# Two broadcast bias rows loaded behind element 4's inputs, and taken up three steps later on GpSimd

### Which function is being tuned?

```python
x = x + tanh(g_xattn[0]) * L0_xattn(ctx, ctx, layernorm(x))
x = x + tanh(g_ffn[0])   * L0_ffn(layernorm(x), ...)      # ... @ kernel + bias + LoRA; bias is [512]
x = x + tanh(g_xattn[1]) * L1_xattn(layernorm(x), ctx, ctx, ...)
x = x + tanh(g_ffn[1])   * L1_ffn(layernorm(x), ...)      # ... @ W_base.T + b_base + experts; b_base is [512]
```

### What does the change do?

In SyncE's list the two bias loads go from ahead of element 4's three loads to behind them. In GpSimd's list the scaling of the first bias row and its addition to element 0 go behind two layernorm scales and one key addition. Nothing is computed otherwise.

```diff
@@ SyncE @@
             load_x(3)
             load_context_turned(3)
             load_context(3)
-            sp.dma_start(gbias[:, 0], bias0.unsqueeze(0).to_broadcast([P, D])).then_inc(on["bias_in"], 16)
-            sp.dma_start(gbias[:, 1], b_base.unsqueeze(0).to_broadcast([P, D])).then_inc(on["bias_in"], 16)
             load_x(4)
             load_context_turned(4)
             load_context(4)
+            sp.dma_start(gbias[:, 0], bias0.unsqueeze(0).to_broadcast([P, D])).then_inc(on["bias_in"], 16)
+            sp.dma_start(gbias[:, 1], b_base.unsqueeze(0).to_broadcast([P, D])).then_inc(on["bias_in"], 16)
             sp.dma_start(wo_raw[:], wo).then_inc(on["wo_in"], 16)
             load_x(5)
@@ GpSimd @@
             w0_low(3)
             ln_scale(1, 0)
             ln_scale(0, 3)
-            bias_by_gate(0)
-            add_bias(1, 0)
             ln_scale(0, 4)
             ln_scale(1, 1)
             k_add(3)
+            bias_by_gate(0)
+            add_bias(1, 0)
             wq_low(0)
             add_bias(1, 1)
             ln_scale(1, 2)
```

### Where does the old version spend its time?

How to read it: one execution, slowest core, us unless ns; L and a number is a source line. 1 busy time by engine, 2 the same in 40 slices (tenths; PEclk the granted TensorE clock), 3 DMA queues, 4 the chain that set the end, 5 groups by cost and what they waited for, 6 DMA issues and landing times.

```text
span 237.8 us, 5110 instructions
## 1 busy us (share of the span) xinstructions
PE 227.3 (96%) x1658; PEld 167.4 (70%) x1658; DVE 192.7 (81%) x518; ACT 140.8 (59%) x313; POOL 132.9 (56%) x213
## 2 busy tenths in 40 slices
PE   7999979999999999999999999999988999999994
PEld 7886667878878867667567576666764757678883
DVE  6568599685778995998987999989799998784861
ACT  2779869674453258378278473793884269635420
POOL 5336799989998954623533428838630215755500
PEclk9999999999999999999999999999999999999999
DMA  6999899010000000000000000000010100101112
GB/s 216 382 430 367 229 394 386 4 44 0 3 0 1 3 0 3 1 3 1 0 4 0 0 3 3 1 0 4 0 47 0 41 6 1 48 0 44 44 47 88
DMA packets 6793, 16.93 MB, mean 71 GB/s; under 512 B 1008, under 2 KB 1008, under 8 KB 6000
## 3 DMA queue, kind: packets, MB, share of 16 engines
q1 hardware_dynamic: 6480, 16.60, 18.9%
q10 hardware_dynamic: 288, 0.01, 0.1%
HBM read 14.51 MB, written 2.10 MB: 70 GB/s over the span
## 4 chain that ended last, share of the span: by engine, by line
PE 70%; DVE 9%; POOL 6%; DMA 6%; issue 5%; SPq 2%; ACT 1%; ACTq 0%; POOLq 0%; DVEq 0%
PE bank L1552 37%; PE bank L1543 6%; PE bank L1694 6%; PE bank L1663 5%; PE bank L1681 5%; DMA PT<-in_lora_a 3%; PE bank L1708 3%; DMA gbias<-in_b_base 3%; DVE QM L1204 2%; PE bank L1614 2%; POOL rstd L413 2%; PE bank L1606 2%; PE bank L1686 2%; PE bank L1600 2%; PE bank L1568 1%
## 5 line engine op out<-in xcount | busy, mean ns | idle before, releaser
L716 ACT ACTIVATE PT<-bank 128x512 f32<-128x512 f32 x64 | 34.2, 598 | 27.8 <-PE bank L1686 27.8
L1184 DVE TENSOR_REDUCE NMHL<-bank 128x4 f32<-128x512 f32 x64 | 40.2, 679 | 2.7 <-PE bank L1663 2.2
L627 ACT ACTIVATE XN<-X,shift,rstd 128x512 f32<-128x512 f32 x32 | 26.0, 815 | 10.6 <-POOL shift L414 10.4
L1134 DVE SCALAR_TENSOR_TENSOR X<-bank,small,X 128x512 f32<-128x512 f32 x24 | 17.9, 744 | 12.2 <-PE bank L1552 12.0
L374 POOL TENSOR_TENSOR HT<-UT,HT 128x512 fp32r<-128x512 f32 x8 | 10.3, 1287 | 27.3 <-ACT HT L563 27.3
L425 POOL TENSOR_TENSOR X<-X,gbias 128x512 f32<-128x512 f32 x16 | 20.5, 1284 | 8.6 <-ACT XN L627 8.3
L1113 DVE BATCH_NORM_STATS2 stats<-X 128x6 f32<-128x512 f32 x32 | 21.9, 685 | 4.0 <-DMA X<-in_x 3.7
L1552 PE MATMUL bank<-wq_s,HT 128*128 128x512 f32 x96 | 24.6, 404 | 0.0
L1552 PE MATMUL bank<-wo_s,HT 128*128 128x512 f32 x96 | 24.4, 403 | 0.0
L1552 PE MATMUL bank<-w_s,H 128*128 128x512 f32 x96 | 24.3, 402 | 0.0
L1543 PEld LDWEIGHTS bank<-ident,XN 128*128 128x128 f32 x128 | 15.0, 141 | 10.4 <-issue 8.9
(11 more groups left out here) (150 smaller groups left out, 491.5 us busy)
## 6 DMA issues: line engine op xcount, KB each, us to landing
X<-in_x SPq DMA_DIRECT2D x8, 256.0 KB, 7.0
ct<-in_ctx_t SPq DMA_DIRECT2D x8, 256.0 KB, 7.0
C<-in_ctx SPq DMA_DIRECT2D x8, 256.0 KB, 5.4
out<-X SPq DMA_DIRECT2D x8, 256.0 KB, 2.0
PT<-in_lora_a SPq DMA_DIRECT2D x1, 1024.0 KB, 7.7
w_raw<-in_w SPq DMA_DIRECT2D x1, 1024.0 KB, 10.2
PT<-in_lora_b SPq DMA_DIRECT2D x1, 1024.0 KB, 12.1
wq_raw<-in_wq SPq DMA_DIRECT2D x1, 1024.0 KB, 13.9
```

Of the source, the lines that this page charges most:

```text
L627: act.activation(XN[:, n % XNBUF], X[:, s], ACT.Identity, bias=shift[:, layer, s], scale=rstd[:, layer, s]).then_inc(xn_ready[layer], 1)
L716: act.activation(PT[:, 2 * (n % TILES) + n // TILES], bank_of(f"S2_{s}_{n}")[:], ACT.Exp).then_inc(on["exp1_done"], 1)
L1134: dve.scalar_tensor_tensor(out=X[:, s], in0=y, scalar=scale, in1=X[:, s], op0=ALU.mult, op1=ALU.add).then_inc(resid_done[layer], 1)
L1184: dve.tensor_reduce(NMHL[:, s % 2, gp, :, 0, 2 * m:2 * m + 2].rearrange("p g r -> p r g"), bank_of(f"S1_{s}_{n}")[:].rearrange("p (r g t) ...
```

### How long did it take before?

| what | value |
|---|---|
| time, median of 3 runs | 238.66 us (238.58 to 239.71) |
| the profiled execution, its own time | 239.64 us |
| its span in the trace | 237.8 us |
| PE busy | 227.3 us, 96% |
| DVE busy | 192.7 us, 81% |
| ACT busy | 140.8 us, 59% |
| POOL busy | 132.9 us, 56% |
| POOL L425, the bias addition | 16 times, mean 1284 ns |
| granted TensorE clock | 9 tenths or more in all 40 slices |

### What was expected?

The prediction took TensorE to bound the whole span, with the chain of waits through GpSimd from about 28 to 50 us. It added 1.6 us of GpSimd's delay: 238.7 + 1.6 = 240.3 us, range 238.3 to 241.6.

### Did it help?

Slower: a run takes 1.9% more time than it did.

The kernel became slower: 243.44 us (median of 6 runs, 242.13 to 245.65) against 239.19 us for the kernel before in the same comparison, a ratio of 1.0189 with a 95% interval of 1.0156 to 1.0222. The forecast was 240.3 us with a range to 241.6 us, so the direction was right and the size, 4.25 us, was not.

A forecast was written before the change was run, and what follows sets the result against it.

The forecast's parts named there:

- Element 4's tile comes about 4 us earlier, VectorE's wait of 2.25 us and TensorE's gap of 1.36 us go: Gain at element 4's load: tile about four microseconds earlier, removing VectorE's 2.25 us wait and TensorE's 1.36 us gap at 32.67.
- The pair lands near 33.3 us, since the queue is nearly empty: Bias loads behind element 4's ctx load: issued at about 27.9 and 28.4, 5.4 us for the pair, landing near 33.3.
- GpSimd waits for the pair, and its later steps run 1.9 us late: GpSimd waits from about 30.5; scaling and addition end at 35.3, so wq's split starts 1.9 us later than 33.38.
- Wo lands some 3 us later and ScalarE stands still, so TensorE's gain is lost again: Output weight some 3 us later than 32.9; ScalarE stands still, and TensorE loses its 32 us gain at its next products.
- Of GpSimd's delay of 1.9 us 1.6 reach the end: From GpSimd's late steps to the kernel's end: 1.6 of the 1.9 us expected to arrive, giving 240.3 us.
- Nothing behind gives much back: Rest of the kernel behind GpSimd's late steps: most of the delay stays, 1.6 of 1.9 us reaching the end.

### Why was the prediction right in direction and wrong in size?

The main cause of the measured 4.25 us is the place of the two bias loads in the queue. Behind element 4's ctx load, which SyncE holds back until 27.3 us, they no longer run in the hole that the queue has there (DMA share from 26 to 28 us 0.91 before, 0.01 after) but against the loads behind them. The pair lands at 34.2 us and not near 28.4, the weight wo at 36.7 and not at 32.9. This opens two paths to the first query product that are nearly equal in length: TensorE's gap of 3.65 us with slow products behind it, and GpSimd's wait of 3.53 us for the pair. With the load order changed alone the kernel took 247.56 us against 238.87; with the bias rows already 128 times in DRAM but in the new place it still took 242.50 against 238.83. Moving GpSimd's steps softens the late pair, but is not free: with the loads in their old place and only GpSimd's steps moved the kernel took 241.17 us against 238.83, through a wait for element 4's moments. So the two halves do not add up to the 4.25 us.

- *Element 4's tile comes about 4 us earlier, VectorE's wait of 2.25 us and TensorE's gap of 1.36 us go.* Right for both waits. The tile was there when VectorE came at 26.52 us, 2.5 us earlier than before; when exactly it landed is not shown. TensorE transposed it at 30.95 and not at 32.67 us, without a gap.
- *The pair lands near 33.3 us, since the queue is nearly empty.* Nearly: 34.2 us, 6.6 us after its first issue and not 5.4. The queue was nearly empty (DMA share 0.01), but that did not shorten the pair: it had taken 6.6 us before as well (from 21.8 to 28.4). The 0.9 us went straight into the next term.
- *GpSimd waits for the pair, and its later steps run 1.9 us late.* The mechanism was right and the term mis-sized: 2.99 us (wq's low half at 36.37 and not 33.38). That this chain counts in full was shown with GpSimd's steps moved alone, the loads as before: its chain was 1.43 us late, the query product 1.44 us, and the time 241.17 us against 238.83.
- *Wo lands some 3 us later and ScalarE stands still, so TensorE's gain is lost again.* The delay was 3.8 us and ScalarE stood 4.19 us, but this is the main step that failed: the forecast let this path end at zero, the gain of before against the loss, and gave it no term of its own. VectorE stood as well, 4.10 us for element 5's tile, and TensorE's LoRA products came 1.73 us later than before, gain already deducted. Added to that, TensorE's granted clock fell to 0.50 (1.2 GHz) after it had idled from 36 to 39 us, and the 24 products behind it took 2.90 and 4.09 us in place of 1.67 and 2.95, together 2.3 us more. The sum of 4.05 us, less the 0.45 us that TensorE had been waiting before at 52 us, is the 3.6 us by which the query product was late. The Trainium skill, "TensorE: Matmul & The Clock Gate", section "What's actually happening", describes two clock levels, 1.2 GHz for an engine that was idle and 2.4 GHz for a busy one. The trace agrees, with 0.50 as the granted clock from 39 to 44 us, behind the idle stretch, and 1.00 from 24 to 36 and from 46 us on.
- *Of GpSimd's delay of 1.9 us 1.6 reach the end.* This was the other part that failed. Where GpSimd's chain alone was late, all of it arrived (1.43 and 1.44 us), and the sum named one path where two compete, and the longer one sets the time. With TensorE's gap filled with transposes the clock stayed at full level and the products were fast again, but the time was 243.29 us against 238.83: GpSimd's chain stood right behind, and the query product was still 2.91 us late. With GpSimd's wait filled with other work the time was 244.15 us against 238.83: TensorE's gap remained. Only with both was it less, 242.09 us against 238.87. The remaining 3.2 us between the medians (2.4 us at the query product of the trace) come from the late weight wo: its chain of waits runs from wo's landing over ScalarE and VectorE to GpSimd, which waits 2.51 us for VectorE's moments, and on to the query product. No run brought wo back to its old time with the loads in the new order.
- *Nothing behind gives much back.* Right: in all seven changed kernels the span grew by what the first query product was late, within 0.2 us.

The Trainium skill, "DMA: Bandwidth & Descriptors", section "Queues, rings and completion order", says that each DMA engine takes up the descriptors of a queue in ring order. The trace agrees as far as it shows this: wo, issued behind the pair and 0.76 us later than before (28.59 for 27.83), landed 3.8 us later, behind the pair.

What the runs do not settle: whether ScalarE's or VectorE's wait held TensorE's products after the change (their ends lie 0.06 us apart; no run removed one of them), and how the 4.25 us divide between the paths, as each hides the other. Where GpSimd worked through its wait, wo landed 0.9 us later; 0.5 to 0.8 us of that are a later issue, behind a wait of TensorE at 24 us that has nothing to do with the edit.

### What carries over to other kernels?

A load queue that is issued in order has holes where an issue waits for a buffer. A load ahead of such a wait runs in the hole, here at the price of a TensorE gap of 1.36 us; the same load behind it delays everything that follows, so before moving one look at the DMA share of the stretches on either side of the wait. When a load becomes late, follow every engine that waits for anything behind it, and add up each path to the next place where they meet: the longest counts, and a repair of one path alone shows next to nothing when a second lies 0.65 us behind it. Before reading a difference between two traces as an edit's effect, look whether it is there ahead of the edited step. The TensorE gap of 3.65 us here also cost 2.3 us in the slower products that followed it.

### What did the runs show of the hardware that was not expected?

- Two 256 KB loads issued 0.48 us apart landed 1.6 us apart even when each read its own 128 rows of DRAM; I had expected 0.7. Read as one row 128 times, they landed 1.8 us apart (32.4 and 34.2), and each took 1.8 to 2.0 us longer from issue to landing (4.8 and 6.1 us against 3.0 and 4.1).
- From 30 to 32 us, with the two broadcast loads under way and the 1 MB of wo queued behind them, the DMA engines moved 86 GB/s at a busy share of 0.59; with the rows in full they moved 354 GB/s at 1.03.
- A gap of 1.36 us (before) and gaps of 0.96 and 0.64 us (with the first gap filled) left TensorE's granted clock at full level; after 3.65, 2.75 and 7.46 us it was at 1.2 GHz for some microseconds. In one of six executions after the change the mean clock was still 1.000, and that one took 243.6 us, no less than the median, which fits GpSimd's chain being nearly as late.
